# Routing one slot earlier, weight shifts in the first group, and k's first loads on ScalarE's queue

**Profiler page.** The page is one execution under the profiler, slowest core; times in us unless marked ns, Lnnn a source line. Parts: engine busy times, 40 slices in busy tenths (PEclk is TensorE's granted clock), DMA queues, the critical chain, the costliest instruction groups (busy, mean ns, idle before and its releaser), DMA issues. The chain is left out here.

```text
span 1811.7 us, 45445 instructions
## 1 busy us (share of the span) xinstructions
PE 1673.9 (92%) x14254; PEld 1384.4 (76%) x14255; DVE 1170.1 (65%) x3765; ACT 827.6 (46%) x1916; POOL 973.2 (54%) x1537
## 2 busy tenths in 40 slices
PE   6789999999999999999999999999939999999999
PEld 5567777777777777777787777776539999999998
DVE  4556777877777777777777777786444444444443
ACT  2345555555555555555555555554312222222222
POOL 5244655556565565655656455561235555555554
PEclk9889999999999999999999999996559999999999
DMA  5454544444344454444444444334011211111111
GB/s 151 107 143 115 126 106 112 124 98 125 101 108 130 93 127 109 109 123 98 123 105 112 110 110 121 89 85 117 1 34 43 44 44 42 45 40 44 43 44 37
DMA packets 170528, 164.78 MB, mean 91 GB/s; under 512 B 122278, under 2 KB 139138, under 8 KB 170362
## 3 DMA queue, kind: packets, MB, share of 16 engines
q1 hardware_dynamic: 153946, 142.33, 31.5%
q0 software_dynamic: 13344, 19.74, 3.9%
q10 hardware_dynamic: 3072, 0.61, 0.2%
HBM read 113.43 MB, written 48.82 MB: 90 GB/s over the span
## 5 line engine op out<-in xcount | busy, mean ns | idle before, releaser
L1049 DVE TENSOR_REDUCE nmax<-s_bank 98x2 f32<-98x392 f32 x768 | 421.0, 556 | 238.6 <-PE s_bank L697 226.2
L905 ACT ACTIVATE prob<-st_bank 98x392 f32<-98x392 f32 x768 | 380.7, 496 | 416.2 <-PE st_bank L715 399.6
L697 PE MATMUL s_bank<-kst,qst 96*98 96x196 bf16 x1536 | 270.2, 260 | 52.2 <-DVE nmax L1049 32.3
L697 PEld LDWEIGHTS s_bank<-kst,qst 96*98 96x98 bf16 x1536 | 161.8, 126 | 163.6 <-DVE nmax L1049 100.7
L715 PE MATMUL st_bank<-qst,kst 98*98 98x196 bf16 x1536 | 258.5, 256 | 1.3 <-ACT prob L905 0.8
L1549 ACT ACTIVATE hT<-h_bank 128x768 f32<-128x768 f32 x101 | 81.9, 811 | 337.7 <-PE h_bank L1507 327.4
L1277 POOL TENSOR_TENSOR qkT<-qkT,part 96x448 f32<-96x448 f32 x105 | 108.2, 1031 | 201.3 <-ACT part L813 201.3
L1515 PE MATMUL y_bank<-x_sb,hT 128*128 x1212 | 214.0, 327 | 0.6 <-DVE y L1588 0.6
L1515 PEld LDWEIGHTS y_bank<-x_sb,hT 128*128 128x128 f32 x1212 | 194.6, 190 | 1.3 <-issue 1.2
L983 DVE CUSTOM_DVE_ANT_0 junk<-h,wg_sb 112x192 bf16<-112x192 f32 x448 | 184.9, 448 | 0.3
L715 PEld LDWEIGHTS st_bank<-qst,kst 98*98 98x98 bf16 x1536 | 161.1, 128 | 28.9 <-issue 24.6
(11 more groups left out here) (133 smaller groups left out, 2924.6 us busy)
## 6 DMA issues: line engine op xcount, KB each, us to landing
x_sb<-xT_dram SPq DMA_DIRECT2D x112, 336.0 KB, 3.6
parts<-part SPq DMA_DIRECT2D x384, 73.5 KB, 2.8
qst<-parts SPq DMA_DIRECT2D x384, 73.5 KB, 2.3
kst<-parts SPq DMA_DIRECT2D x384, 73.5 KB, 2.3
token_rows<-h SPq DMA_DIRECT2D x16, 594.1 KB, 4.7
x_sb<-w_dram SPq DMA_DIRECT2D x4, 576.0 KB, 6.1
qst<-nT ACTq DMA_DIRECT2D x128, 4.6 KB
expert_lists<-tok_now,place_i POOLq DMA_INDIRECT x112
```

The lines of the kernel that those rows point to most:

```text
L697: mm = pe.matmul(s_bank[hd % S_BANKS][0:QC, k * TOK:(k + 1) * TOK], qst[0:SK, f, s, k * QC:(k + 1) * QC], kst[0:SK, f, s, :], start=True, ...
L905: act.activation(prob[:, prob_of(i, slot), :, :], st_bank[slot % 2][0:QC, 0:2 * TOK].rearrange("p (k t) -> p k t", k=2), ACT.Exp, scale=fl ...
L1049: dve.tensor_reduce(nmax[:, :, stack_of(hd)], s_bank[hd % S_BANKS][0:QC, 0:2 * TOK].rearrange("p (k t) -> p k t", k=2), AX.X, ALU.max, neg ...
```

**Timings so far.**

- time, median of 3: 1817.16 us (1812.55 to 1822.8)
- profiled execution: 1813.55 us, span 1811.7 us
- TensorE busy: 1673.9 us (92%)
- VectorE busy: 1170.1 us (65%)
- ScalarE busy: 827.6 us (46%)
- GpSimd busy: 973.2 us (54%)
- mean granted TensorE clock: 0.961

**Computes.**

```python
h = patchify(x) @ W.T + b                       # (64, 196, 768) -> (64, 196, 192)
n = layernorm(h)
q, k, v = (n @ wq.T + bq) * 16 ** -0.5, n @ wk.T + bk, n @ wv.T + bv
q, k = p_rope(q), p_rope(k)                     # per head, 12 heads of 16
h = h + (softmax(q @ k.T) @ v) @ wo.T + bo
n = layernorm(h)
top = argmax(n @ Wg + bg)                       # one of 4 experts for each token
y = gelu(n @ W1[e] + b1[e]) @ W2[e] + b2[e]     # W1[e]: 192 x 768
h = h + y for e == top
```

**Change tried.** The jobs of the routing stand one slot earlier each (`hot` 10 to 9, `seen` 11 to 10, `route` 1 to 0, `place` 2 to 1), and the logits of step 1 stand in slots 0, 1, 5 and 8. The eight shifts of W1 are made in steps 1 to 3 of the first group, with a semaphore for each expert's weights, and SyncE loads the four rows that they use with expert 0's weights, and expert 3's weights with expert 2's. For the first three images of the first group ScalarE issues the six loads of k, at fixed places of its prologue, and SyncE only the six of q; for the other images SyncE issues six of q and then six of k, in place of the two in turn.

```diff
--- before.py
+++ after.py
@@ -86,8 +86,8 @@
 FINISH = (("trO", 0, 3), ("trO", 1, 4), ("divide", 0, 3), ("divide", 1, 6), ("trN", 0, 8))
 WO_SLOT = 10
 ADD_SLOT = 11
-D_SLOTS = ((1, 5, 8, 9), (1, 5, 8, 9), (8, 9), (1, 5, 8, 9))
-ROUTE = ((1, "hot", 10), (1, "seen", 11), (2, "route", 1), (2, "place", 2))
+D_SLOTS = ((1, 5, 8, 9), (0, 1, 5, 8), (8, 9), (1, 5, 8, 9))
+ROUTE = ((1, "hot", 9), (1, "seen", 10), (2, "route", 0), (2, "place", 1))
 LISTS = ((2, 3), (2, 9), (3, 5), (3, 5), (3, 6), (3, 8), (3, 8))
 MAXIMA = (("negmax", 7), ("trM", 9), ("shift", 9))
 
@@ -152,14 +152,14 @@
         first, last = kind == "first", kind == "last"
         done = (not (first and i == 0), not (first and i <= 1), not first)
         jobs = jobs_of(i, not last, done, not (last and i == 3))
-        if last:
-            jobs += [(slot, "adjust", 2 * i + f) for f, slot in enumerate(ADJUST_SLOTS)]
+        if first:
+            jobs += [(slot, "adjust", sum(map(len, ADJUST[:i])) + n) for n, slot in enumerate(ADJUST[i])]
         out.append(sorted(jobs, key=lambda job: job[0]))
     return out
 
 
 FIRST_SCORES = NT + 1
-ADJUST_SLOTS = (2, 4)
+ADJUST = ((), (2, 6), (2, 6), (1, 4, 6, 9))
 WORK_JOBS = ("adjust", "patchA", "trH", "qk", "trQ", "V", "trO", "trN", "wo", "trM", "route")
 WORK_BANKS = 3
 S_BANKS = 2
@@ -294,7 +294,7 @@
         wtok_loaded = sem("wtok_loaded")
         loaded = sem("loaded")
         loaded2 = sem("loaded2")
-        w1_loaded = sem("w1_loaded")
+        w1_loaded = [sem(f"w1_loaded{e}") for e in range(NE)]
         table_step = sem("table_step")
         table_made = sem("table_made")
         pick_step = sem("pick_step")
@@ -430,6 +430,14 @@
             PARTS_INC = 16 * 2 * 3
             HOT_STEPS, ROUTE_STEPS = 7, 12
 
+            def stack_loads(eng, f, q):
+
+                dst, order = ((qst, Q_PARTS), (kst, K_PARTS))[q]
+                for n in range(NSPLIT):
+                    eng.dma_start(dst[n:SK:NSPLIT, f, :, :].rearrange("d h t -> d (h t)"),
+                                  parts_d[f][order[n], q].rearrange("(d h) x -> d (h x)", d=HD)
+                                  ).then_inc(stacked[f], 16)
+
             block = ctx.enter_context(nc.Block(no_gpsimd_drain=True))
 
             @block.sync
@@ -462,14 +470,17 @@
 
                 def prepare_phase2(e):
 
+
                     low, high = w1[:, :, 0, :], w1[:, :, 1, :]
-                    sp.dma_start(w1a_sb[0:KC, e, :], low[:, e, :]).then_inc(w1_loaded, 16)
-                    sp.dma_start(w1a_sb[KC:128, e, :], high[0:128 - KC, e, :]).then_inc(w1_loaded, 16)
-                    for f in range(2):
-                        sp.dma_start(w1b_sb[64 * f:64 * f + 64, e, :],
-                                     high[128 - KC:KC, e, f * HID // 2:(f + 1) * HID // 2]).then_inc(w1_loaded, 16)
-                    row = (b1[0], low[0], low[64], high[128 - KC])[e]
-                    sp.dma_start(shift_rows[NE * e:NE * e + NE], row).then_inc(w1_loaded, 16)
+                    for r, row in enumerate((b1[0], low[0], low[64], high[128 - KC]) if e == 0 else ()):
+                        sp.dma_start(shift_rows[NE * r:NE * r + NE], row).then_inc(w1_loaded[0], 16)
+                    for x in {0: (0,), 1: (1,), 2: (2, 3), 3: ()}[e]:
+                        sp.dma_start(w1a_sb[0:KC, x, :], low[:, x, :]).then_inc(w1_loaded[x], 16)
+                        sp.dma_start(w1a_sb[KC:128, x, :], high[0:128 - KC, x, :]).then_inc(w1_loaded[x], 16)
+                        for f in range(2):
+                            sp.dma_start(w1b_sb[64 * f:64 * f + 64, x, :],
+                                         high[128 - KC:KC, x, f * HID // 2:(f + 1) * HID // 2]
+                                         ).then_inc(w1_loaded[x], 16)
 
                     if e == 0:
                         sp.wait_ge(pool_set, 5)
@@ -495,11 +506,9 @@
                             sp.dma_start(parts_d[f][which, q].rearrange("p (c t) -> p c t", c=2),
                                          parts[which][:, 2 * q:2 * q + 2, cols]).then_inc(parts_out[f], 16)
                     sp.wait_ge(parts_out[f], (group + 1) * PARTS_INC)
-                    for n in range(NSPLIT):
-                        for dst, q, which in ((qst, 0, Q_PARTS[n]), (kst, 1, K_PARTS[n])):
-                            sp.dma_start(dst[n:SK:NSPLIT, f, :, :].rearrange("d h t -> d (h t)"),
-                                         parts_d[f][which, q].rearrange("(d h) x -> d (h x)", d=HD)
-                                         ).then_inc(stacked[f], 16)
+                    stack_loads(sp, f, 0)
+                    if not (isinstance(group, int) and group == 0 and f < GI - 1):
+                        stack_loads(sp, f, 1)
 
                 def run(bd):
                     g = bd.g
@@ -797,7 +806,7 @@
 
                     e, f = n // 2, n % 2
                     if n == 0:
-                        pe.wait_ge(w1_loaded, 16 * 5 * NE)
+                        pe.wait_ge(w1_loaded[0], 16 * 8)
                         pe.wait_ge(pick_step, 4)
                     bank, written = begin(bd, i, "adjust", n)
                     pe.matmul(bank[:, 0:HID // 2], shift_of[:, e, :],
@@ -867,6 +876,11 @@
                         act.dma_start(qst[SK + s:SK + s + 1, image, :, :],
                                       nT[s * NH:(s + 1) * NH, :]).then_inc(shifted, 16)
 
+                def first_k(f):
+
+                    act.wait_ge(parts_out[f], PARTS_INC)
+                    stack_loads(act, f, 1)
+
                 def read_o(image, q, before=None):
                     act.wait_ge(pv_written, image * NH + 4 * q + 4)
                     if before is not None:
@@ -879,7 +893,11 @@
                     if bd.kind == "prologue":
                         for n in range(ROUNDS):
                             do_jobs(bd, 0, n, 0)
+                            if n == NT:
+                                first_k(0)
+                        first_k(1)
                         do_jobs(bd, 1, 1, -1)
+                        first_k(2)
                         return
                     if bd.kind == "tail":
                         read_o(B - 1, 2)
@@ -1186,8 +1204,8 @@
 
                 def add_shift(bd, i, n):
                     e, f = n // 2, n % 2
-                    if n == 0:
-                        dve.wait_ge(w1_loaded, 16 * 5 * NE)
+                    if f == 0:
+                        dve.wait_ge(w1_loaded[e], 16 * (4 if e else 8))
                     bank, read, _ = reader(bd, i, "adjust", n)
                     half, some = slice(f * HID // 2, (f + 1) * HID // 2), slice(64 * f, 64 * f + 64)
                     dve.tensor_tensor(w1a_sb[:, e, half], w1a_sb[:, e, half], bank[:, 0:HID // 2], ALU.add)
```

**Estimate beforehand.** TensorE was taken as the limit in the steady groups, busy 70.97 of 75 us. The terms summed as 1817 - 14 - 11 + 6 - 10 + 2 = 1790 us, 8 in 10 between 1780 and 1804 us.

**Effect.** The kernel now needs 3.1% less time.

The changed kernel takes 1760.6 us (median of 4, 1758.09 to 1762.58) against 1817.3 us before (1812.55 to 1822.8): a ratio of 0.9686, with a 95% interval of 0.9656 to 0.9716. The prediction was 1790 us, 1780 to 1804 us.

A forecast was written before the change was run, and what follows sets the result against it.

The forecast's parts named there:

- the 1.14 us of TensorE for VectorE's patch addition: Steady groups: places a slot earlier remove this wait once a group; fourteen give 16 us, counted as 14.
- only take load off VectorE ahead of the routing: Steady groups: claimed as the sole effect of moving step 1's logits; no time of its own in the sum.
- the eight shifts of W1: Last group, at half clock: a shift holds TensorE 1.6 us, two run at full clock; about 11 us leave.
- TensorE's wait for the fifth image's stack of k: First group: SyncE's queue comes about 9 us earlier, so the 6.90 us wait and some 3 us slow clock go; 10 off.
- 6 us for the shifts: First group: the moved shifts return at full clock at half the price or less, 5 to 6 us; 6 added.
- 2 us for ScalarE: Prologue: ScalarE issues loads 3.7 us an image where its copies are on the chain, costing 1 to 3 us; 2 added.
- The rival in which the kernel gets slower: Exponentials 8 us late, routing product waiting for the scan, shifts meeting full TensorE in first group: about 1828 us; slower 0.03.

**Why the forecast had the direction right and half of the size.**

The time went down by 56.7 us (1817.3 to 1760.6 us) where 27 us were forecast. By stages of the profiled executions, 50.9 us in all, 29.6 us left the thirteen periods between steady groups (14 forecast), 25.3 us the last group (11 forecast), and 3.9 us were lost at the two ends (2 us of gain forecast for the first group). **The main cause is two-fold: each steady group is 2.3 us shorter, of which 2.0 us are TensorE's idle time (4.27 us a group before, 2.29 us after), and the last group, from the last steady group's places to the expert table, no longer stays at half clock (mean granted clock 0.86 in place of 0.67).**

**The steady groups: the right wait, and a second one missed.** The forecast took one wait a group away, the 1.14 us of TensorE for VectorE's patch addition, which stood behind the places (the place of each token in its expert's list), and counted 14 us. That wait is gone. With only the tables of the routing and the logits changed, the period of a group went from 76.74 to 74.40 us, and the kernel to 0.981 of its time before. Moving only the logits and the first two routing jobs gave 1.08 us of it, and moving the routing's product and the places the other 1.26 us. The failed step is the sentence that the earlier logits "only take load off VectorE ahead of the routing", which put their gain at nothing. A group has four steps of twelve slots, and before, VectorE had logits in slot 9, the choice of the experts in slot 10 and a scan that counts them in slot 11 of step 1, in front of maxima of scores that TensorE wants at the end of step 1 and the head of step 2. TensorE waited 0.93 us for a maximum there, and 0.39 us for ScalarE's `prob` 2.5 us earlier; with these jobs moved the one wait left at that place is 0.32 us. VectorE's load was part of TensorE's path wherever a maximum stood behind it.

**Why the places were so dear.** The conversion of 112x7 places takes 0.17 us alone, and took 0.91 us in every steady group before, as it started 0.15 us after a GpSimd subtraction of 1.03 us and ended with it (427.50 + 0.91 = 428.41 us against 427.35 + 1.03 = 428.38 us). In all groups after the change it takes 0.17 us, and in the run that moved the logits and the first two routing jobs but left the product and the places it took 0.91 us in all fourteen steady groups. So about 0.74 us of the 1.14 us wait was this meeting, by subtraction: no run moved the conversion away from GpSimd alone. The Trainium skill's "SBUF — State Buffer", section "Who interferes with whom", says that a VectorE cast can need the port pair that it shares with GpSimd, and that whichever starts first holds it for its whole instruction; the traces agree, with 0.91 against 0.17 us.

**The last group: the own time was right, the clock was left out.** The forecast priced the eight shifts of W1 (for each a product of TensorE and two additions of VectorE) at about 1.6 us each at half clock, 11 us in all, and took the half clock as given. Their own time was right: their products kept TensorE busy for 11.7 us there. With the shifts moved to the first group, the loads of W1 put in the order that they need, and nothing else changed, the last stage shrank by 27.6 us (137.0 to 109.4 us), at a mean granted clock of 0.87 in place of 0.67. With the routing's tables changed and the shifts left where they were it stayed at 135.7 us and 0.67. The failed step is to take the clock of a stretch from the trace of before as if the stretch would keep it. In the changed kernel 31.7 us of TensorE's busy time left the stage. Its end now also waits for loads: TensorE stands 8.8 us for loads of q and k there, where the kernel before had no such line.

What in the shifts holds the clock down is not settled. With the changed kernel and only the products made again in the last group, the mean clock there was 0.77 and the kernel 1.4% slower than the change; with only VectorE's additions made again, 0.68 and 1.1% slower, though TensorE had little more to do. In the kernel before, in the one with the routing's tables alone and in the one with the additions made again, the clock falls within two microseconds after a wait of 1.05 us of TensorE for a division by VectorE. But in the run with only k's loads moved TensorE had the same wait at the same place, and the clock held for another 15 us there, which gave 7.5 us. In the changed kernel the clock falls too, is back after 3.4 us, falls again, and is back 6.5 us after TensorE had stood 3.98 us for a load of q; with the shifts alone moved it came back 7 us after a wait of 4.27 us for such a load. With the products made again it came back without a wait of that kind, so this is not shown to be the cause either. What lets the clock rise was not tried. A clock that only depends on how the jobs happen to fall in time isn't excluded: of the four executions with the additions made again one took 1765 us with a mean clock of 0.974 for the whole kernel, and the others 1773 to 1779 us with 0.961 to 0.964; the change itself has 0.975 to 0.979 in its four.

**The first group: the wait went, the gain did not come.** The forecast took 10 us off for TensorE's wait for the fifth image's stack of k and the slow clock behind it, and added 6 us for the shifts and 2 us for ScalarE, which is blocked while it issues loads. With k's loads alone moved the first places came 8.05 us earlier, just what 10 less 2 us gives. In the changed kernel the wait of 6.90 us did go, SyncE reached the fifth image's parts 6.0 us earlier (9 were forecast), and the first exponential was 2.7 us later (1 to 3 were forecast). But the first places come at 199.4 us there, where k's loads alone give 189.2 us. Shifts and tables together so cost 10.2 us and not 6, or 11.7 us when the slot of 1.55 us is counted by which the tables bring the places forward; a new wait of 2.27 us at a shift's product and a clock of 0.77 to 0.80 from 140 to 156 us are in it. The mis-sized term is the 6 us for the shifts in the first group, but its right size stays open: two other runs whose code is the same up to there have 194.6 and 194.8 us, so some 5 us differ from one execution to the next, and the tables alone brought the first places 3.8 us later than before (201.0 against 197.2 us), with a new stretch of half clock from about 145 to 159 us.

**The three parts nearly add up.** Alone they have ratios of 0.9814, 0.9941 and 0.9950; their product is 0.9707, inside the interval of the whole (0.9686, 0.9656 to 0.9716), so the times show no gain beyond the parts. One exchange between them is plain in the traces all the same: with the shifts moved and SyncE issuing all loads, TensorE stood 7.28 us for the first weights, and in the changed kernel no shift waits for weights.

**The rival in which the kernel gets slower** had the routing's product wait 1 us a group for the scan, the first exponentials 8 us late, and the shifts meet a full TensorE. The scan moved one slot with the product, and TensorE's waits in the steady groups after have no such line; the exponentials were 2.7 us late. The 1828 us given for it is not the sum of its terms either: if the one wait only takes the other's place, the shifts give back all of their 11 us and the loads gain nothing, it is 1817 + 8 = 1825 us.

**What to carry to other kernels.**

When a VectorE chain is moved by a slot, list every wait of TensorE that ends on VectorE within two slots of it, before and behind, and not only the longest; here nearly half of the steady groups' gain was in waits that had not been listed. Look for short VectorE instructions that last several times their shortest, and at what GpSimd runs meanwhile. Work taken out of a stretch at half clock may be worth more than its own time, and one should forecast that as a case of its own: here, with the shifts alone moved, it was 27.6 us for 11.7 us of products. Such a gain can also hang on how the jobs fall in time, so look at the granted clock of several executions before relying on it.

**What the runs showed of the hardware that was not expected.**

A 112x7 conversion on VectorE lasts 0.17 us alone and 0.91 us beside a 1.03 us GpSimd subtraction that started 0.15 us earlier; it ends with it.

The granted clock can stay at 0.50 while TensorE is almost always busy (52.69 of 55 us in the last group of the kernel before), and be 1.00 over a stretch in which it is busy 8.06 of 10 us. Busy time by stretch of the changed kernel:

```profile
1249.00:1259.00 10.00, 8.06 (x92) 5.58 (x90) 5.33 (x28) 5.87 (x15) 6.04 (x7) 1.00 0.02 1
```

A busy share in the profile is thus no guide to the clock by itself: at half clock the same work fills more of the stretch.
